# Inverse of the softmax sums: from logarithm and exponential on ScalarE to reciprocals on VectorE in two halves

### What does this kernel compute?

```python
# x: (4, 4096, 1024); 16 heads of 64; causal attention, then a feed-forward part
qkv = jnp.einsum('btc,cd->btd', x, W_attn) + b_attn
q, k, v = jnp.split(qkv, 3, axis=2)                       # split in heads
att = jnp.einsum('bhqd,bhkd->bhqk', q, k) * HEAD_DIM ** (-0.5)
att = jnp.where(causal[None, None], att, -jnp.inf)
att = jax.nn.softmax(att, axis=-1)                        # the sums in question
y = jnp.einsum('bhqk,bhkd->bhqd', att, v)
y = jnp.einsum('btc,cd->btd', y, W_proj) + b_proj
x = _layernorm(x + y)
x = _layernorm(x + ffn(x))   # shared expert + 8 experts, weights of the top 2, gelu
```

### What does the change do?

The logarithm and the exponential on ScalarE go. VectorE forms the reciprocal of the 128x512 tile in two instructions of 256 columns: the first of them in step 3 of the next group, ahead of that step's reduction, the second in step 4, ahead of the multiplication (for the last group of a pair's four, whose steps are few, the steps are counted on into what follows). GpSimd moves a third piece, the upper output rows into `yl[0]`, so that the multiplication is one instruction of 128 rows where there were two of 64.

```diff
-            def log_sum(p, g):
-                e.wait_ge(pool.sem, pool.at("l", p, g))
-                r = rl[(p * NG + g) % 2]
-                e.activation(r[:], r[:], AF.Ln).then_inc(act.sem, act.step("ln", p, g))
-
-            def inverse_sum(p, g):
-                e.wait_ge(act.sem, act.at("ln", p, g))
-                r = rl[(p * NG + g) % 2]
-                e.activation(r[:], r[:], AF.Exp, scale=-1.0).then_inc(act.sem, act.step("rl", p, g))
...
-                if k > 2 and i == 2:
-                    log_sum(*steps[k - 3][:2])
-                    inverse_sum(*steps[k - 3][:2])
-            log_sum(NP - 1, NG - 1)
-            inverse_sum(NP - 1, NG - 1)
...
+            def inverse(p, g, part):
+                if part == 0:
+                    e.wait_ge(pool.sem, pool.at("l", p, g))
+                r = rl[(p * NG + g) % 2][:, part * 256:(part + 1) * 256]
+                e.reciprocal(r, r).then_inc(dve.sem, dve.step("rl", p, g, part))
+
             def divide(p, g):
-                e.wait_ge(act.sem, act.at("rl", p, g))
-                r = rl[(p * NG + g) % 2]
-                for h in range(2):
-                    rows_h = slice(64 * h, 64 * h + 64)
-                    i = e.tensor_mul(ftv[rows_h, p, g * 512:(g + 1) * 512], yl[h][rows_h, :], r[rows_h, :])
-                i.then_inc(dve.sem, dve.step("ft", p, g))
+                e.wait_ge(dve.sem, dve.at("rl", p, g, 1))
+                e.tensor_mul(ftv[:, p, g * 512:(g + 1) * 512], yl[0][:], rl[(p * NG + g) % 2][:]
+                             ).then_inc(dve.sem, dve.step("ft", p, g))
...
             for k, (p, g, i) in enumerate(steps):
+                if k > 3 and i == 3:
+                    inverse(*steps[k - 4][:2], 0)
                 if k > 4 and steps[k - 4][2] == 0:
+                    inverse(*steps[k - 5][:2], 1)
                     divide(*steps[k - 5][:2])
                 if k and i == 0:
                     keep(*steps[k - 1][:2])
...
+            inverse(NP - 1, NG - 2, 1)
             divide(NP - 1, NG - 2)
             keep(NP - 1, NG - 1)
+            inverse(NP - 1, NG - 1, 0)
+            inverse(NP - 1, NG - 1, 1)
             divide(NP - 1, NG - 1)
...
                 e.tensor_copy(r[0:64, :], yl[0][64:128, :])
-                e.tensor_copy(r[64:128, :], yl[1][0:64, :]).then_inc(pool.sem, pool.step("l", p, g))
+                e.tensor_copy(r[64:128, :], yl[1][0:64, :]).then_inc(pool.sem, pool.step("lc", p, g))
+                e.wait_ge(pool.sem, pool.at("lc", p, g))
+                e.tensor_copy(yl[0][64:128, :], yl[1][64:128, :]).then_inc(pool.sem, pool.step("l", p, g))
```

### What did one profiled run look like?

One profiled execution on the slowest core, in us unless ns is written; L12 is line 12 of the kernel. 1 busy time (PEld: TensorE's weight loads), 2 busy tenths in 40 slices (PEclk: granted clock), 3 DMA queues, 4 the chain that ended last, 5 costly groups with the idle time before them and its releaser, 6 DMA issues.

```text
span 2305.6 us, 41861 instructions; the slowest of 8 cores (2291.8 to 2305.6 us)
## 1 busy us (share of the span) xinstructions
PE 2060.2 (89%) x15062; PEld 1172.6 (51%) x15062; DVE 1042.1 (45%) x1344; ACT 1193.4 (52%) x1804; POOL 368.9 (16%) x458
## 2 busy tenths in 40 slices
PE   4986998875899999999987989999999999999977
PEld 2653544432344444344443456666666666666654
DVE  5265888888655554554422754111111111111373
ACT  2464777666788888888996442222222222222222
POOL 2010000000000100100020000233333333333240
PEclk9998999885899999999999999999999999999989
DMA  9449666460679878977977310455335255511633
GB/s 156 107 93 180 138 129 130 107 177 1 87 129 145 134 142 116 143 141 101 156 176 154 124 60 10 156 183 183 96 124 183 68 171 174 171 29 31 211 101 146
DMA packets 74278, 291.79 MB, mean 127 GB/s; under 512 B 26641, under 2 KB 26929, under 8 KB 57442
## 3 DMA queue, kind: packets, MB, share of 16 engines
q0 software_dynamic: 42720, 180.50, 40.3%
q1 hardware_dynamic: 31362, 108.62, 15.1%
HBM read 453.54 MB, written 129.50 MB: 253 GB/s over the span
## 4 chain that ended last, share of the span: by engine, by line
PE 76%; DVE 8%; issue 6%; ACT 5%; DMA 4%; POOL 0%; DVEq 0%; ACTq 0%; SPq 0%; POOLq 0%
PE pst L680 18%; PE px L659 18%; PE pst L506 10%; PE py L525 9%; PE py L450 6%; PE py L445 3%; DVE qh L864 3%; PE px L465 3%; PE pst L564 3%; ACT att L758 2%; DMA v_rows<-vst 2%; PE pst L465 2%; PE pst L510 1%; ACT gap L730 1%; PE py L639 1%
## 5 line engine op out<-in xcount | busy, mean ns | idle before, releaser
L758 ACT ACTIVATE att<-pst 128x1024 bf16<-128x1024 f32 (+3 forms) x640 | 548.6, 893 | 78.8 <-PE pst L506 40.8
L810 ACT ACTIVATE hT<-px,b 128x256 bf16<-128x256 f32 x496 | 207.9, 471 | 665.1 <-PE px L659 663.2
L680 PE MATMUL pst<-wbuf,hT 128*128 128x512 bf16 x1984 | 447.0, 380 | 14.1 <-DVE xo L1223 14.0
L506 PE MATMUL pst<-qh,kh 128*128 128x512 bf16 (+3 forms) x1280 | 341.2, 349 | 44.6 <-ACT att L758 41.1
L659 PE MATMUL px<-xg,wbuf 128*128 128x256 bf16 x2944 | 325.1, 273 | 23.7 <-DVE xg L1110 23.6
L525 PE MATMUL py<-att,va 128*128 128x512 bf16 (+3 forms) x1280 | 334.8, 347 | 0.9 <-ACT att L758 0.9
L1110 DVE CAST xg<-py 128x512 bf16<-128x512 f32 x92 | 63.7, 692 | 571.2 <-PE py L639 571.2
L659 PEld LDWEIGHTS px<-xg,wbuf 128*128 128x128 bf16 x2944 | 286.4, 98 | 60.2 <-issue 27.3
L680 PEld LDWEIGHTS pst<-wbuf,hT 128*128 128x128 bf16 x1984 | 191.5, 98 | 227.2 <-issue 17.4
L1343 POOL DMA_INDIRECT wbuf<-ffn_w,widx x184 | 182.5, 992 | 460.8 <-PE py L639 230.6
L836 DVE TENSOR_REDUCE mx<-px 128x2 f32<-128x1024 f32 (+3 forms) x168 | 176.7, 1052 | 145.3 <-PE px L465 70.4
(11 more groups left out here) (183 smaller groups left out, 2111.7 us busy)
## 6 DMA issues: line engine op xcount, KB each, us to landing
ffn_w<-ffn_w POOLq DMA_DIRECT2D x72, 1024.0 KB, 16.7
v_rows<-vst SPq DMA_DIRECT2D x64, 256.0 KB, 8.2
va<-v_rows SPq DMA_DIRECT2D x8, 2048.0 KB, 26.4
wbuf<-ffn_w SPq DMA_DIRECT2D x16, 1024.0 KB, 5.6
y_rows<-yst SPq DMA_DIRECT2D x46, 256.0 KB
k_rows<-kT SPq DMA_DIRECT2D x8, 1024.0 KB, 12.4
kh<-k_rows SPq DMA_DIRECT2D x16, 512.0 KB, 7.4
xo<-x_own SPq DMA_DIRECT2D x16, 512.0 KB, 23.5
```

Of the source, the lines that this page charges most:

```text
L506: m = mm(x[:, h * 512:h * 512 + n], kh[p % 2][h][:, lo:lo + 128], qh[p % 2][h][:, q0:q0 + n], start=True, stop=not diagonal(g, i))
L680: x = mm(pst[a][:, dc * 512:(dc + 1) * 512], hT[:, hc * 256 + a * 128:hc * 256 + (a + 1) * 128], wbuf[:, col:col + 512], start=(hc == 0), ...
L758: e.activation(att[k % 4][:, o * 1024:(o + 1) * 1024].rearrange("p (h n) -> p h n", h=2)[:, :, 0:n], X[o][:].rearrange("p (h n) -> p h n", ...
L810: x = e.activation(hT[:, hc * 256:(hc + 1) * 256], ps[hp % 2][:, o * 256:(o + 1) * 256], AF.Gelu, bias=b1[:, col:col + 1])
```

### What were the times without the change?

| | |
|---|---|
| time, median of 3 runs | 2310.8 us (2308.93 to 2394.95) |
| profiled execution's own time, and its span | 2306.68 us, 2305.6 us |
| granted TensorE clock of the 8 cores | 0.963 to 0.964 |
| attention, 602 to 1262 us (660 us): busy PE, ACT, DVE, POOL | 604.0, 576.8, 308.8, 69.8 us |
| granted TensorE clock, 602 to 1100 us | 1.00 |

### What was expected?

TensorE was taken to bound attention (604 of 660 us), ScalarE close behind. Seven pairs lose 27 us, the last wins 3, the end costs 2, some 8 are swallowed: +18 us, 2329 us, range 2288 to 2352.

### What happened to the run time?

Run time went up by 1.4%.

The changed kernel took 2342.4 us (median of 4 runs) where the kernel before, on the same chip, took 2309.9. The ratio is 1.014, with a 95% interval of 1.0117 to 1.0164. The forecast was 2329, with a range to 2352.

What follows compares the result with a forecast made beforehand.

Steps and rivals of the forecast that it cites:

- The length of a reciprocal: On VectorE, about 6 ns a column from a small reciprocal 83 ns longer than a cast: 1.75 us for a half.
- the rival: The 83 ns are a fixed cost: a half takes 0.5 us, fits VectorE's gaps, ScalarE waits come back whole, 2289 us.
- The gain on ScalarE: In attention, at most about 0.7 us in each of 32 groups, 22 us, comes back, though 40 us of work go.
- Groups 0 and 1, 1.35 us lost in each: VectorE's chain from step 2's reduction takes 6.9 us, ending at 643.1 where TensorE began its unit at 641.74.
- Group 2, 1.9 us lost: TensorE's unit waiting for VectorE's chain comes a step sooner in group 2, so about 1.9 us are lost.
- Group 3, 0.7 us won: In group 3 of a pair 0.7 us are won, set against the losses in groups 0 to 2.
- The number of pairs that lose, seven: Seven pairs lose 3.9 us each, 27 us in all.
- The last pair: It has hardly any units that wait on VectorE's chain, and wins 3 us.
- The end, 2 us lost: The last group's inverse stands alone before the projection and costs 2 us more.
- 8 us swallowed by TensorE's other waits for ScalarE: Some 8 us of other waits for ScalarE are swallowed, taken off the sum of losses.
- the sign: Slower, by 18 us; chances: faster by over 2% 0.06, within 2% 0.80, slower by over 2% 0.14.

### Why was the prediction right, and where its sum was short?

Attention goes over 8 pairs of heads, each pair over groups 0 to 3 of 16, 12, 8 and 4 steps; the inverse of a group's sums is formed during the next group. The main cause: each reciprocal of 128x256 takes 1.74 us on VectorE, and the two of a group stood, with the multiplication, on the chain from one reduction of the row maxima to the maxima that TensorE needs, for a short unit of matmuls, in step 4 or 5. With plain copies in their place, so that no inverse is computed, the kernel took 2284.7 us instead of 2341.4, and with the same reciprocals in steps where VectorE owes TensorE nothing it took 2302.8.

- **The length of a reciprocal**, estimated as 1.75 us from one small reciprocal of 16 columns: right, 1.74. From 253 ns at 16 columns to 1740 at 256 it is 6.2 ns a column; the rival, a fixed cost and a half of 0.5 us, falls. The estimate laid all 83 ns by which the small reciprocal outlasted a cast on its 16 columns; nothing before the result showed that, and 83/16 is 5.2 ns, to which the cast's own time a column has to be added. A copy of the same 128x256 tile took 0.28 us. The Trainium skill, in "VectorE: DVE Perf Modes", "First, the fixed hardware budget", says that the reciprocal is an iterated divide with a repeat count of 8. No run here shows the steps inside; the whole reciprocal takes 6.1 times as long as the copy (1.74 and 0.28 us), nearer 6 than 8.
- **The gain on ScalarE**, at most 22 us of the 40 us of work taken off it: right for the waits, which fell from 41.1 to 21.0 us. As a bound on the whole gain it was too low: the kernel with copies, which still stand on VectorE's chain, won 25 us, 8 of them in group 3, about 1.0 us in each of eight pairs instead of the 0.7 that a group was given.
- **Groups 0 and 1, 1.35 us lost in each** by a chain on VectorE of 6.9 us from reduction to unit: nearly right, 0.94 and 1.25. In group 1 of the first pair that stretch took 6.72 us where it had taken 5.56.
- **Group 2, 1.9 us lost**: too small, 3.13. TensorE's wait for the maxima (2.2 to 2.7 us) was foreseen, what it does to the clock was not. After it the granted clock was 0.50 for about 3.4 us, 1.7 us of work lost each time. With eight matmuls that compute nothing put into the wait the clock stayed at 1.00 and the group lost 1.49. Over six pairs the difference, 1.64 us each, is 10 of the 32 us that the mean over the cores rose. The Trainium skill, in "TensorE: Matmul & The Clock Gate", Part 1, "What's actually happening", says that the clock passes at half rate unless activity releases it; the rows agree, at 1.2 GHz after the wait and 2.4 before it.
- **Group 3, 0.7 us won**: wrong, 0.4 lost. The step that failed was to take this group as limited by ScalarE alone. It is only four narrow steps long, and the inverse of the group before has to be finished before its outputs can be copied out. The changed kernel, core 2, the last group:

```profile
1271.11 1.29 DVE L906 COPY yl<-py 128x512 f32<-128x512 f32 x2 [1.33 <-PE py L525]
...
1272.59 0.61 POOL L1308 COPY rl<-yl 64x512 f32<-64x512 f32 x1 [16.31 <-DVE yl L906]
...
1273.24 0.61 POOL L1309 COPY rl<-yl 64x512 f32<-64x512 f32 x1
...
1273.98 0.61 POOL L1311 COPY yl<-yl 64x512 f32<-64x512 f32 x1
...
1274.70 3.36 DVE L914 RECIPROCAL rl<-rl 128x256 f32<-128x256 f32 x2 [2.31 <-POOL yl L1311]
...
1278.17 0.69 DVE L918 TENSOR_TENSOR ft<-yl,rl 128x512 bf16<-128x512 f32 x1
1278.97 1.29 DVE L906 COPY yl<-py 128x512 f32<-128x512 f32 x2
```

  From copy to copy it is 7.86 us, the length of the group in nearly every pair; VectorE starts the second copy without waiting for TensorE. Moving the inverse in the other groups left it at 7.92 (mean over five pairs), and copies for the reciprocals brought it to 6.52.
- **The number of pairs that lose, seven**: it was six. In the seventh the reductions become narrow (0.7 us, then 0.4, instead of 1.2) and end in its group 1, and it took 0.2 us less than before. The last pair won 3.3 us; 3 had been forecast.
- **The end, 2 us lost**: too small, 3.4; TensorE's wait before the projection (the matmuls right behind attention) went from 6.6 to 10.0 us, as GpSimd's third copy, the two whole reciprocals and their hand-overs stand alone there.
- **8 us swallowed by TensorE's other waits for ScalarE**: hardly; only the 0.5 us a pair by which groups 0 and 1 fell short of the forecast can be this, some 3 us.

The sum on core 2: 4.4 us in the first pair (its first group is not in this count), five times 5.73 in the next, less 0.2 and 3.3 in the last two, 3.4 at the end: 33.0 us. The mean over the cores rose by 32.4 (2298.1 to 2330.5). So the sign, the mechanism and the reciprocal's length were right. The size was short by about 14 us. Upwards went the clock (10 us), group 3 (7), the waits that were not swallowed (5) and the end (1); downwards the seventh pair (4) and a wait in group 2 that by itself was shorter than forecast (2 to 3). That the forecast came as close as it did is so in part luck: these errors cancelled in part.

### What carries over to other kernels?

Before work is moved to an engine with idle time, follow what that engine hands over next: 80 us more on VectorE, half idle, cost 32 us in one place, and the same instructions in other steps won some 6 us against the kernel before (2302.8 and 2309.5). Price a new wait of TensorE not only by its length but also by the granted clock in the stretch behind it. And a stage that repeats in long and short groups needs its chain worked out for the shortest one too, where a latency that the others hide is the whole length.

### What did the runs show of the hardware that was not expected?

- After TensorE's waits of 2.2 to 2.7 us for the maxima in group 2 of the changed kernel the granted clock fell to 1.2 GHz for about 3.4 us in each of six pairs on core 2, and in 47 of 48 cases on the eight cores; after waits of 1.2 to 1.6 us for the same unit in groups 0 and 1 it stayed at 2.4 GHz. With two multiplications of 64 rows instead of one of 128 the waits in those groups grew to 2.1 to 2.6 us, and on core 2 nine of twelve were followed by such a fall.
- On core 4 of the changed kernel the clock also fell three times where a pair begins, once right behind a wait of only 1.1 us in a stretch with few matmuls (the wait, then the stretches of 2 us):

```profile
1131.59 1.01 PE L525 MATMUL py<-att,va 128*128 128x512 bf16 x2 [1.13 <-DVE yl L906]
```

```profile
1128.00:1130.00 2.00, 1.28 (x8) 0.45 (x7) 1.90 (x2) 2.00 (x3) 0.00 (x0) 1.00 0.00 0
1130.00:1132.00 2.00, 0.87 (x4) 0.14 (x2) 1.90 (x4) 1.63 (x2) 0.37 (x1) 0.86 0.61 164
1132.00:1134.00 2.00, 2.00 (x7) 0.54 (x6) 1.16 (x2) 0.00 (x0) 1.46 (x3) 0.50 0.93 195
```

  So the length of a single wait does not say it all, and what does was not tried.
- Eight idle matmuls in a wait of TensorE, 1.9 us of work that computes nothing, kept the clock at 2.4 GHz behind it (granted 1.00) and shortened the kernel by 6.2 us in the mean over the cores; the median time went from 2341.4 to 2332.9 us.
